# Two-layer graph attention: the layer-2 column maximum taken earlier in VectorE's iteration, its use on TensorE one block later

## The diff under test

VectorE takes the layer-2 column maximum before the weights of slot 0 instead of after them. TensorE transposes it after the block of slot 2 instead of slot 1, and spreads the row maximum after the block of slot 3 instead of slot 2. The row maximum, the shift, the exponentials, the pack, the transpose of the packed factors, the copy, the store and load of `g2_rows`, and the start of the high parts of `v2` follow one slot later each. In SyncE's program the store and load of `g2_rows` move from slot 9 to slot 10, so the load of the third adjacency tile, issued in slot 9, comes before them instead of after. No instruction is added or removed.

```diff
-    L_GROW2 = 7
+    L_GROW2 = 8
     L_JUDGE = 9
-    L_HIGH2 = 6
+    L_HIGH2 = 7
...
-                        if l2 and L == L_CHAIN2 + 1:
+                        if l2 and L == L_CHAIN2 + 2:
                             turn_amax2(i, l1)
-                        if l2 and L == L_CHAIN2 + 2:
+                        if l2 and L == L_CHAIN2 + 3:
                             spread_A2(i)
...
-                        if l2 and L == L_CHAIN2 + 4:
+                        if l2 and L == L_CHAIN2 + 5:
                             act.wait_ge(clamped2, i)
...
-                    if L == 0:
-                        dve.wait_ge(v2_raw, i * T)
-                        nc.vector.tensor_reduce(amax2[:], a, AX.X, ALU.max).then_inc(amax2_ready, 1)
-                    if L == 3:
+                    if L == 4:
                         dve.wait_ge(A2_ready, i)
...
-                    if L == 5:
+                    if L == 6:
                         dve.wait_ge(exp2_ready, 2 * i)
...
+                def column_max2(i):
+                    dve.wait_ge(v2_raw, i * T)
+                    nc.vector.tensor_reduce(amax2[:], raw2[:, :, D], AX.X, ALU.max).then_inc(amax2_ready, 1)
...
-                        if l2 and L == L_CHAIN2 + 2:
+                        if l2 and L == L_CHAIN2:
+                            column_max2(i)
+                        if l2 and L == L_CHAIN2 + 3:
                             row_max2(i)
```

## What the kernel has to compute

```python
def gat_layer(x, mask, W, a_src, a_dst, bias, concat):
    xl = (x @ W).reshape(B, N, H, F)
    asrc = jnp.einsum('bnhf,hf->bnh', xl, a_src)
    adst = jnp.einsum('bnhf,hf->bnh', xl, a_dst)
    e = jax.nn.leaky_relu(asrc[:, :, None, :] + adst[:, None, :, :], NEG_SLOPE)
    e = jnp.where(mask[..., None], e, NEG_INF)
    attn = jax.nn.softmax(e, axis=1)
    out = jnp.einsum('bsdh,bshf->bdhf', attn, xl)
    ...
mask = (adj > 0) | jnp.eye(N, dtype=bool)[None]
h = jax.nn.elu(gat_layer(x, mask, W1, att_src1, att_dst1, b1, concat=True))   # 4 heads of 128
h = gat_layer(h, mask, W2, att_src2, att_dst2, b2, concat=False)              # 1 head of 256
x = _layernorm(x + h)
```

## Where the time went without the edit

| | |
|---|---|
| median of 3 runs | 926.08 us (925.37 to 930.87) |
| profiled execution, its own time | 924.61 us |
| profiled execution, span | 922.7 us |
| TensorE matmul busy | 807.2 us (87%) |
| VectorE busy | 753.3 us (82%) |
| ScalarE busy | 477.7 us (52%) |
| GpSimd busy | 197.7 us (21%) |
| chain that ended last, by engine | PE 38%, DVE 31%, issue 12%, ACT 7%, DMA 6% |
| mean granted TensorE clock | 0.963 |

### Profiler output for the unedited kernel

One profiled execution on the slowest core, in us unless ns is written; L12 is line 12 of the kernel. 1 busy time (PEld: TensorE's weight loads), 2 busy tenths in 40 slices (PEclk: granted clock), 3 DMA queues, 4 the chain that ended last, 5 costly groups with the idle time before them and its releaser, 6 DMA issues.

```text
span 922.7 us, 25892 instructions
## 1 busy us (share of the span) xinstructions
PE 807.2 (87%) x9409; PEld 748.2 (81%) x9409; DVE 753.3 (82%) x1759; ACT 477.7 (52%) x1553; POOL 197.7 (21%) x199
## 2 busy tenths in 40 slices
PE   1568978999989997999989997999989999999772
PEld 1467977998889986998889986999879998998661
DVE  3498849798988988889898987889898989995473
ACT  1825765766447652675537652575538653553200
POOL 0001200220503123130413214130322214101122
PEclk9879999999999999999999999899999999999887
DMA  5433222512155123422144132432145131302112
GB/s 193 143 110 121 71 93 92 165 56 105 52 163 166 31 93 116 167 84 106 41 145 163 35 110 87 170 120 93 42 132 184 37 110 58 99 2 73 43 52 67
DMA packets 46749, 92.06 MB, mean 100 GB/s; under 512 B 5712, under 2 KB 32016, under 8 KB 45584
## 3 DMA queue, kind: packets, MB, share of 16 engines
q1 hardware_dynamic: 46608, 90.23, 29.4%
HBM read 73.27 MB, written 8.55 MB: 89 GB/s over the span
## 4 chain that ended last, share of the span: by engine, by line
PE 38%; DVE 31%; issue 12%; ACT 7%; DMA 6%; POOL 3%; SPq 1%; DVEq 0%; ACTq 0%; POOLq 0%
DVE p L796 11%; PE acc L522 9%; PE acc L524 8%; PE acc L523 8%; PE proj_ps L487 5%; DVE v L934 3%; DMA adj<-in_adj_dram 3%; DVE v L944 3%; POOL rstd L742 2%; PE proj_ps L464 2%; PE htr_ps L473 2%; ACT v L666 2%; PE misc_ps L464 2%; DVE p L804 2%; DVE hT L817 2%
## 5 line engine op out<-in xcount | busy, mean ns | idle before, releaser
L522 PE MATMUL acc<-v,p 128*128 128x129 f16 (+1 forms) x2560 | 511.7, 234 | 21.2 <-DVE p L796 12.9
L524 PE MATMUL acc<-v,p 128*128 128x129 f16 (+1 forms) x2560 | 510.8, 232 | 0.0
L523 PE MATMUL acc<-v,p 128*128 128x129 f16 (+1 forms) x2560 | 510.7, 232 | 0.0
L796 DVE SCALAR_TENSOR_TENSOR p<-G,ug,mask 128x1024 f32<-128x1024 f32 x256 | 327.0, 1280 | 8.2 <-issue 5.5
L522 PEld LDWEIGHTS acc<-v,p 128*128 128x128 f16 x2560 | 254.1, 99 | 31.7 <-issue 22.6
L523 PEld LDWEIGHTS acc<-v,p 128*128 128x128 f16 x2560 | 253.7, 99 | 14.9
L524 PEld LDWEIGHTS acc<-v,p 128*128 128x128 f16 x2560 | 252.1, 98 | 7.4
L613 ACT ACTIVATE z<-acc,rden 128x128 f32<-128x128 f32 x256 | 93.7, 367 | 133.9 <-DVE rden L809 132.4
L748 POOL TENSOR_SCALAR_AFFINE_SELECT mask<-mask 128x128 int8<-128x128 int8 x64 | 72.4, 1132 | 363.2 <-DVE mask L789 363.2
L487 PE MATMUL proj_ps<-w,hT 128*128 128x258 f32 x512 | 122.8, 382 | 7.3 <-ACT raw L684 6.0
L742 POOL TENSOR_TENSOR rstd<-rstd,halfpow 128x1 f32<-128x1 f32 x64 | 63.8, 997 | 293.7 <-DVE rstd L841 293.7
(11 more groups left out here) (97 smaller groups left out, 874.7 us busy)
## 6 DMA issues: line engine op xcount, KB each, us to landing
adj<-in_adj_dram SPq DMA_DIRECT2D x64, 512.0 KB, 4.2
G<-g_rows SPq DMA_DIRECT2D x40, 512.0 KB, 4.2
x_t<-in_x_dram SPq DMA_DIRECT2D x64, 128.0 KB, 4.8
mask<-mask SPq DMA_DIRECT2D x8, 1024.0 KB, 5.7
y<-in_x_dram SPq DMA_DIRECT2D x64, 128.0 KB, 2.9
out_dram<-y SPq DMA_DIRECT2D x64, 128.0 KB, 1.7
hT<-in_L_gnn_W_dram SPq DMA_DIRECT2D x2, 256.0 KB, 3.2
w<-in_L_gnn_W_dram SPq DMA_DIRECT2D x1, 512.0 KB, 7.9
```

The lines of the kernel that those rows point to most:

```text
L522: nc.tensor.matmul(dst, p_hi, v_lo, start=(s == 0), stop=False)
L523: nc.tensor.matmul(dst, p_hi, v_hi, start=False, stop=False)
L524: return nc.tensor.matmul(dst, p_lo, v_hi, start=False, stop=(s == T - 1))
L796: nc.vector.scalar_tensor_tensor(out=p[:, (par + u) % 2, s, :], in0=G1[:, u % 2, :], scalar=ug1[:, par, 0, s * H + u:s * H + u + 1], in1=m ...
```

## On the chip

Run time went down by 0.56%.

The changed kernel took 919.61 us (median of 20 runs) against 925.18 us for the kernel before (20 runs beside it): ratio 0.9944, interval 0.9927 to 0.9961, or 5.2 us faster (3.6 to 6.8). The profiled execution took 919.36 us, with a span of 917.5 us. One of the 20 runs (1018.72 us, at a mean granted clock of 0.802) was disturbed and is not in the ratio.

The account below looks back on a forecast made before the run. VectorE, with hardly any idle time in these slots, was taken to limit the first gain. The terms, 0.8 + 0.6 = 1.4 us an iteration, gave about 10 us over seven: 916.5 us, range 907 to 925.5 us.

Parts of the forecast that it names:

- three outcomes: Whole kernel's time: faster by over 1% with 0.50, within 1% with 0.44, slower by over 1% with 0.06.
- the wait would be moved and not removed: Iteration's start: column maximum ready at about 256.8 us, but TensorE then waits some 2.3 us for the row maximum.
- The first term: Iteration's start: TensorE's block 4 starts 1.5 us earlier if the clock stays up; half counted, 0.8 us an iteration.
- The second term: SyncE's queue: third adjacency load before g2_rows store and load cuts VectorE's wait and TensorE's xT waits, 0.6 us an iteration.
- The way to slower: Clock falls longer behind the moved wait; factors' copy delays first projection: 1 us an iteration lost, 933 us.

## Looking back

### Why the prediction was right on the side and the range, and too high in its sum

**The main cause.** The change took 5.2 us off (919.6 against 925.2 us), mainly because TensorE's clock fell less often at the head of an iteration. Before it TensorE stood 3.1 to 4.8 us at a stretch for the column maximum, and in the profiled execution the clock fell in four of six iterations. With it TensorE runs one more block first and stands twice, at most 1.8 us and then 2.3 us, and the clock fell in one. A slot is the time of one block on TensorE, and its slot 8 is the first that needs all eight weight tiles that VectorE forms in the head. Counted from VectorE's first work to the start of slot 9, the heads of the six iterations took 81.5 us before and 77.3 us after: 4.2 of the 5.2 us between the profiled executions. Only 0.2 of them lie in the two iterations whose clock stayed up on both sides. Over all runs the mean granted clock rose from 0.964 to 0.969. That is worth 4.5 us by a high estimate (925 us times the difference) and 2.4 us by the way time and clock went together among 60 runs of the kernel before. Holding the clock up with 36 needless matmuls in the remaining wait took the changed kernel to 915.6 us, at a mean clock of 0.975, though TensorE's block of slot 4 began no earlier than in the changed kernel (4.59 us into the iteration).

**The chances.** The likeliest of the prediction's three outcomes, over 1% faster with 0.50, did not come; 0.56% faster is the middle one, which had 0.44.

**That the wait would be moved and not removed held.** The prediction put the end of the row maximum at about 260.7 us and the new wait at some 2.3 us; it ran from 260.47 us for 0.27 us, and TensorE waited 2.27 us. All told TensorE's two waits came to 20.7 us, against 23.1 before.

**The first term, half of "1.5 us gained if the clock stays up", came out near its size, in part by luck.** The prediction took 0.8 us an iteration for the earlier start of TensorE's blocks; the six heads gave 0.7 us each on the mean. But the 1.5 us compared a new iteration at full clock with an old one in which the clock had fallen. Where the clock stayed up in both kernels, TensorE's block of slot 4 began 4.77 us after VectorE's first work before and 4.59 us after, and slot 9 began after 12.46 and 12.37 us: the moved wait and VectorE's eighth tile, which ended after 11.91 us in either kernel, allowed 0.1 us. The gain was 1.4 to 2.4 us in the three iterations that lost the clock before and kept it now, and 1.4 us were lost in the one in which it fell for longer. Nor was removing the wait worth anything by itself: with the row maximum two slots earlier six waits of 2.27 us vanished, 13.6 us, but slot 9 still began after 12.37 us, and 2.4 us came back. Only with five small VectorE instructions moved out of these slots as well did slot 9 begin some 0.5 us earlier; that kernel took 913.9 us. And the prediction counted seven iterations, where six have the wait.

**The second term, 0.6 us an iteration from the queue's order, is the step that failed.** Over seven iterations it made 4.2 of the 10 us. It took TensorE's waits for xT, 21.2 us less one of 15.1 us, as 1 us in each of six iterations. Only 1.7 of these 6.1 us lie in the iterations; the rest lies ahead of them, where the order does not reach. With the change the 1.7 us went, and so did VectorE's 6.9 us of waiting for adjacency tiles in the iterations, but the part of the profiled execution behind the heads became only 1.0 us shorter. With the new order alone the kernel took 1.6 us less than before (interval 0 to 3.2), and VectorE then waited longer for ScalarE instead (41.6 against 34.8 us).

**The way to slower did not come.** No new wait of the first projection for the factors' copy stands in the profile after.

**What stays open.** The measured parts do not add up. Putting the old queue order back into the changed kernel cost 4.4 us (0.8 us left of 5.2), while the column maximum first and the chain one slot later each gave 4.6 and 4.7 us alone with that order. In the profiled execution of the first the clock fell in three of six heads, which explains 3.1 us there; whether the order itself makes the clock fall more often is not shown. The mean clocks follow the times in most versions, but not in that one (worth 3.0 us by the high estimate) nor in the kernel before with 48 needless matmuls (worth 9.6 us, measured 2.5, with 2.7 more spent in the first iteration). The intervals are 1.6 to 2.7 us either way.

**Why one execution differs from the next.** The Trainium skill, "TensorE: Matmul & The Clock Gate", Part 1, says that the check of TensorE's activity runs freely and is not started by the kernel, so the same kernel loses different amounts of time from run to run. The traces agree: before the change the clock stayed up behind waits of 3.07 and 3.53 us and fell behind 3.06 and 3.16 us, and runs of the change lay between mean clocks of 0.966 and 0.973.

### What to carry to other kernels

When a wait of the engine that seems to set the pace is to be shortened, find the next point where it needs another engine's result, and see when each of the two arrives there at full clock. Here TensorE and VectorE's eighth tile came within 0.1 us of each other, so that ending the wait alone gave nothing there, and only ending both gave some 0.5 us an iteration. Break one long wait of TensorE into short ones and compare the granted clock over many runs, not in one profile. And before a wait's total is shared out over the iterations, see where in the span its parts lie: of 6.1 us taken for the iterations, 1.7 us were in them.

### What the runs showed of the hardware that was not expected

Needless matmuls made the kernel faster: 36 of them, 2.0 us an iteration in a wait of 2.27 us, took 4 us off the time, by a mean granted clock of 0.975 instead of 0.969. Waits of up to 1.8 us followed by 2.27 us lost the clock in one of six iterations of one profiled execution, in three of six of a second (the old queue order put back) and in five of six of a third (the small instructions moved); up to 1.8 us followed by 1.0 us lost it in none.
